# Parity copies of the keys with 32-row score products, and the two halves of the expert evictions exchanged between ScalarE and VectorE

### What is the reference?

```python
def ffn(x):                       # 16 experts, 4 chosen per token, width 256
    top_val, top_idx = top_k(x @ router_weight.T + router_bias, 4)
    router_scores = scatter(softmax(top_val), top_idx)
    gate_up = einsum('th,ehd->etd', x, gate_up_proj) + gate_up_proj_bias[:, None, :]
    gate, up = gate_up[..., ::2], gate_up[..., 1::2]
    gate = minimum(gate, 7.0)
    up = clip(up, -7.0, 7.0)
    glu = gate * sigmoid(gate * 1.702)
    out = einsum('etd,edh->eth', (up + 1.0) * glu, down_proj) + down_proj_bias[:, None, :]
    return (out * router_scores.T[:, :, None]).sum(0)

def attention(q, latent_kv):      # 16 heads of 16, 256 keys, causal
    qh, kh, vh = heads(q @ Wq.T), heads(k), heads(v)     # k, v = latent_kv @ Wkv_expand.T
    scores = where(causal, einsum('bhqd,bhkd->bhqk', qh, kh) / sqrt(16), finfo.min)
    return merge(softmax(scores) @ vh) @ Wout.T
```

### What does the change do?

1. Keys: instead of a copy per head, two copies (even heads and odd heads, the rows of the others zero), for the high and the low part. VectorE makes all four, each of 512 columns; GpSimd makes none.
2. Scores: the product of a pair of heads reads the 32 rows of that pair alone. The masks go first into six banks and start the sums, and the products come in batches of 3, 3 and 2 pairs, interleaved so that neighbours read other rows. The order of TensorE's list is changed to match, and the banks of scores and turns too.
3. Experts: ScalarE evicts the gate as relu(7 - gate) and applies the gelu to 7 minus that. VectorE evicts the up half with the upper limit; the lower limit is in the score product (max, then multiply) and the clip of its own is gone. The scale of the up half goes into the spread scores.
4. Score groups: expert 0 alone, then groups of three, two groups at each of the iterations 2 to 4.

```diff
@@ -43,15 +43,16 @@
 FIRST_SPLIT = 1
 RAW_AT = 11
 GROUP = 3
+GROUPS = [range(0, FIRST_SPLIT)] + [range(i, min(NE, i + GROUP)) for i in range(FIRST_SPLIT, NE, GROUP)]
-KM_FIRST = FIRST_SPLIT + NSPLIT + 2
+KEYS_AT = FIRST_SPLIT + NSPLIT + 1
...
     text = {
         "pe": (
-            "own_spread last_query last_scores own_q last_turn last_values scores.0 scores.1 scores.2 last_column scores.3 "
-            "scores.4 scores.5 last_project scores.6 scores.7 aggregate turn.0 turn.1 turn.2 values.0 turn.3 first.0 values.1 "
+            "own_spread last_query masks.0 last_scores own_q last_turn last_values scores.0 masks.1 scores.1 last_column "
+            "last_project masks.2 scores.2 aggregate turn.0 turn.1 turn.2 values.0 turn.3 first.0 values.1 "
             "turn.4 turn.5 values.2 turn.6 second.0 values.3 values.4 values.5 turn.7 first.1 values.6 values.7 second.1 "
...
         flat = slots[:, :, :].rearrange("p e c -> p (e c)")
-        km = flat[:, 0:NH * SEQ].bitcast(F16).rearrange("p (a h c) -> p a h c", a=2, h=NH)
-        km_experts = -(-NH * SEQ // WE)
-        base = km_experts * WE
+        kpar = flat[:, 0:KT * 2 * SEQ].bitcast(F16).rearrange("p (a k r c) -> p a k r c", a=2, k=KT, r=2)
+        kpar_experts = -(-KT * 2 * SEQ // WE)
+        base = kpar_experts * WE
...
         def score_groups(e):
 
-            return [i for i in range((NE + GROUP - 1) // GROUP) if max(2, 1 + i // 2) == e]
+            return [i for i in range(len(GROUPS)) if 2 + i // 2 == e]
+
+        def group_of(e):
+            return [i for i in range(len(GROUPS)) if e in GROUPS[i]][0]
 
         def over(ap, n=KT):
 
@@ -275,11 +280,14 @@
 
         NP = NH // 2
 
+        BATCH = 3
+        batches = [range(i, min(NP, i + BATCH)) for i in range(0, NP, BATCH)]
+
         def scores_bank(j):
-            return bank[j % 3]
+            return bank[(0, 1, 2, 3, 5, 4, 0, 1)[j]]
 
         def turn_bank(j):
-            return bank[(j + 3) % 4]
+            return bank[(2, 3, 5, 0)[j % 4]]
...
@@ -484,8 +492,7 @@
                 if i >= 2:
 
                     pe.wait_ge(scB_ready, i - 1)
-                for e in range(i * GROUP, min(NE, (i + 1) * GROUP)):
-                    j = e % GROUP
+                for j, e in enumerate(GROUPS[i]):
                     mm = pe.matmul(bank[7 - i % 2][:, j * TC:(j + 1) * TC], pick16[:, e:e + 1].broadcast_to([P, P]), sc16[:, :],
                                    start=True, stop=True)
                 mm.then_inc(scB_mm, 1)
...
-            def scores(j):
+            def masks(b):
+
+                for j in batches[b]:
+                    if j == 3:
+
+                        pe.wait_ge(x2t_ready, 1)
+                    elif j == 4:
+
+                        pe.wait_ge(xn_hi, 1)
+                    elif j == 5:
+
+                        pe.wait_ge(q_ready, 1)
+                    elif j >= 6:
+
+                        pe.wait_ge(p_exp, 2 * (j - 6) + 2)
+                    pe.matmul(scores_bank(j)[:, :], identb[:, :], over(maskb[:, :]), start=True, stop=False)
+
+            def scores(b):
 
                 pe.wait_ge(q_ready, 1)
-                pe.wait_ge(kmhi_ready, NH)
-                pe.wait_ge(kmlo_ready, NH)
-                if j >= 3:
-
-                    pe.wait_ge(p_exp, 2 * j - 4)
-                two = slice(2 * j, 2 * j + 2)
+                pe.wait_ge(kpar_ready, 2 * 2)
                 for n, (kp, qp) in enumerate(((0, 0), (1, 0), (0, 1))):
-                    pe.matmul(scores_bank(j)[:, :], q16[:, qp, 2 * j // HPT, :], km[:, kp, two, :], start=(n == 0), stop=False)
-                pe.matmul(scores_bank(j)[:, :], identb[:, :], over(maskb[:, :]), start=False, stop=True).then_inc(s_mm, 1)
+                    for j in batches[b]:
+                        rows_ = slice(j % 4 * 32, j % 4 * 32 + 32)
+                        mm = pe.matmul(scores_bank(j)[:, :], q16[rows_, qp, j // 4, :], kpar[rows_, kp, j // 4, :, :], start=False, stop=(n == 2))
+                        if n == 2:
+                            mm.then_inc(s_mm, 1)
...
             def turn(j):
 
@@ -558,9 +580,6 @@
                 if j >= 4:
 
                     pe.wait_ge(plo_ready, j - 3)
-                elif j == 0:
-
-                    pe.wait_ge(x2t_ready, 1)
                 else:
 
                     pe.wait_ge(p_exp, 2 * max([i for i in range(NP) if scores_bank(i) is turn_bank(j)]) + 2)
@@ -574,6 +593,9 @@
 
                 pe.wait_ge(plo_ready, j + 1)
                 pe.wait_ge(vlo_ready, 1)
+                if j == 0:
+
+                    pe.wait_ge(p_exp, 12)
                 for hd in (2 * j, 2 * j + 1):
                     terms = three(2)
...
-            def ups(e):
-
-
-                scale = 1 / WS if split(e) else WS
-                act.wait_ge(up_mm, e + 1)
-                if e >= RING:
-
-                    act.wait_ge(h_done, e - RING + 1)
+            def gates(e):
+
+                act.wait_ge(gate_mm, e + 1)
                 for m in range(KT):
-                    act.activation(u[:, e % RING, m, :], bank[2 + e % 2][:, m * TC:(m + 1) * TC], ACT.Identity, scale=scale,
-                                   bias=ub1[:, e, m:m + 1]).then_inc(u_raw, 1)
+                    act.activation(g[:, e % RING, m, :], bank[e % 2][:, m * TC:(m + 1) * TC], ACT.Relu, scale=-1 / WS if split(e) else -1.0,
+                                   bias=gb[:, e, m:m + 1]).then_inc(g_done, 1)
 
             def swishes(e):
-                scale = WS if split(e) else 1.0
+
                 act.wait_ge(g_done, 2 * e + 2)
                 if e >= RING:
 
                     act.wait_ge(h_done, e - RING + 1)
-                act.activation(t[:, e % RING], g[:, e % RING], ACT.Gelu_apprx_sigmoid, scale=1 / scale).then_inc(swish_done, 1)
+                act.activation(t[:, e % RING], g[:, e % RING], ACT.Gelu_apprx_sigmoid, scale=-1.0, bias=limit[:, :]).then_inc(swish_done, 1)
...
             def scores_spread(i):
                 act.wait_ge(scB_mm, i + 1)
-                n = min(NE, (i + 1) * GROUP) - i * GROUP
-                act.activation(scB[:, i * GROUP:i * GROUP + n, :], pairs(bank[7 - i % 2][:, 0:n * TC], n), ACT.Copy,
-                               scale=1 / SS).then_inc(scB_ready, 1)
+                first, n = GROUPS[i][0], len(GROUPS[i])
+                act.activation(scB[:, first:first + n, :], pairs(bank[7 - i % 2][:, 0:n * TC], n), ACT.Copy,
+                               scale=(1 / WS if split(first) else WS) / SS).then_inc(scB_ready, 1)
...
             act.wait_ge(const_ready, 1)
             for e in range(NE + 1):
                 if e < NE:
-                    ups(e)
+                    gates(e)
...
             pool.tensor_tensor(cen0[:, :, :], xT[:, :, :], over(mean0[:, :]), ALU.subtract).then_inc(cen0_ready, 1)
             pool.wait_ge(in_pack, 16)
             early_experts = slice(FIRST_SPLIT, FIRST_SPLIT + NSPLIT)
-            pool.tensor_copy(gb[:, :, :], gub[:, :, 0:2])
-            link("pool", pool, pool.tensor_scalar(ub1[:, :, :], gub[:, :, 2:4], 1.0, WS, ALU.add, ALU.mult))
-            pool.tensor_scalar(gb[:, early_experts, :], gub[:, early_experts, 0:2], WS, None, ALU.mult)
-            pool.tensor_scalar(ub1[:, early_experts, :], gub[:, early_experts, 2:4], 1.0, None, ALU.add).then_inc(const_ready, 1)
+            pool.memset(limit[:, :], GLIM)
+            pool.tensor_scalar(gb[:, :, :], gub[:, :, 0:2], -1.0, GLIM, ALU.mult, ALU.add)
+            link("pool", pool, pool.tensor_scalar(ub1[:, :, :], gub[:, :, 2:4], 1.0, None, ALU.add))
+            pool.tensor_scalar(ub1[:, early_experts, :], gub[:, early_experts, 2:4], 1.0, WS, ALU.add, ALU.mult).then_inc(const_ready, 1)
...
-                if e == KM_FIRST - 1:
+                if e == KEYS_AT:
                     pool.wait_ge(kv_ready, 1)
                     pool.tensor_tensor(k16[:, 1], kT[:, :, :], k16[:, 0], ALU.subtract).then_inc(k_lo, 1)
                     pool.wait_ge(vhi_ready, 1)
                     pool.tensor_tensor(vcols[:, 1, :, :, 0:HD], val64[:, :, :].rearrange("p k (h v) -> p k h v", h=NH), vcols[:, 0, :, :, 0:HD],
                                        ALU.subtract).then_inc(vlo_ready, 1)
-                for hd in range(NH):
-                    if KM_FIRST + hd * (NE - 1 - KM_FIRST) // NH == e:
-
-                        pool.wait_ge(k_lo, 1)
-                        pool.wait_ge(acc_mm, km_experts)
-                        pool.tensor_tensor(km[:, 1, hd, :], k16[:, 1, hd // HPT, :], const("hmask")[:, hd % HPT:hd % HPT + 1].broadcast_to([P, SEQ]),
-                                           ALU.mult).then_inc(kmlo_ready, 1)
...
-            def gates(e):
+            def ups(e):
 
                 scale = WS if split(e) else 1.0
-                dve.wait_ge(gate_mm, e + 1)
+                dve.wait_ge(up_mm, e + 1)
+                if e >= RING:
+
+                    dve.wait_ge(h_done, e - RING + 1)
                 for m in range(KT):
```

(51 more changed lines are left out.)

### What does the profiler show before the change?

How to read it: one execution, slowest core, us unless ns; L and a number is a source line. 1 busy time by engine, 2 the same in 40 slices (tenths; PEclk the granted TensorE clock), 3 DMA queues, 4 the chain that set the end, 5 groups by cost and what they waited for, 6 DMA issues and landing times.

```text
span 133.0 us, 3071 instructions; the slowest of 8 cores (131.1 to 133.0 us)
## 1 busy us (share of the span) xinstructions
PE 112.8 (85%) x1143; PEld 88.2 (66%) x1143; DVE 98.3 (74%) x339; ACT 61.1 (46%) x146; POOL 43.1 (32%) x65
## 2 busy tenths in 40 slices
PE   6899999889989996558599998979999699696930
PEld 1466736649889996558599998766445589474610
DVE  0179996447665599999999987365689989779451
ACT  3108798516785643422446665202077983110200
POOL 3104989820001299999600000020000110117101
PEclk9999999999999999999869999995999999555555
DMA  2999999999999995211623200000000000000001
GB/s 69 160 300 286 336 347 298 342 371 316 342 344 341 337 314 150 79 24 59 150 86 94 68 0 0 0 5 0 0 0 5 2 0 5 5 0 5 0 0 39
DMA packets 5072, 17.56 MB, mean 132 GB/s; under 512 B 705, under 2 KB 1025, under 8 KB 5058
## 3 DMA queue, kind: packets, MB, share of 16 engines
q1 hardware_dynamic: 5058, 17.37, 41.9%
HBM read 17.24 MB, written 0.13 MB: 131 GB/s over the span
## 4 chain that ended last, share of the span: by engine, by line
PE 58%; DVE 23%; issue 11%; POOL 3%; ACT 3%; POOLq 1%; DVEq 0%
PE bank L448 12%; PE bank L330 8%; PE bank L466 8%; DVE chain L1094 4%; PE bank L445 3%; DVE g L1069 2%; PE bank L552 2%; DVE mx L1259 2%; DVE slots L1101 2%; DVE h L1089 2%; PE bank L678 2%; PE bank L570 2%; PE bank L361 2%; PE bank L374 2%; PE bank L377 1%
## 5 line engine op out<-in xcount | busy, mean ns | idle before, releaser
L448 PE MATMUL bank<-xn,slots 128*128 128x129 f32 x208 | 27.0, 285 | 0.0
L448 PEld LDWEIGHTS bank<-xn,slots 128*128 128x128 f32 x208 | 25.7, 201 | 0.0
L466 PE MATMUL bank<-h,slots 128*128 128x129 f32 x104 | 14.3, 284 | 6.4 <-DVE h L1089 6.4
L466 PEld LDWEIGHTS bank<-h,slots 128*128 128x128 f32 x104 | 12.6, 193 | 7.3 <-DVE h L1089 7.3
L789 ACT ACTIVATE t<-g 128x258 f32<-128x258 f32 x16 | 6.7, 417 | 19.9 <-DVE g L1069 19.9
L330 PE MATMUL bank<-ones 128*128 128x512 f16 x41 | 14.0, 485 | 1.5 <-POOL mhalf L891 1.2
L1069 DVE TENSOR_SCALAR g<-bank,gb 128x129 f32<-128x129 f32 x32 | 9.7, 344 | 4.6 <-PE bank L448 3.2
L1094 DVE SCALAR_TENSOR_TENSOR chain<-stage,chain 128x512 f16<-128x512 f32 x13 | 11.4, 892 | 0.7 <-ACT chain L817 0.7
L972 POOL TENSOR_TENSOR crstd<-cvar,mhalf 128x1 f32<-128x1 f32 x5 | 2.7, 548 | 28.0 <-DVE cvar L1196 28.0
L961 POOL TENSOR_TENSOR slots<-k,pack 128x256 f16<-128x256 f16 x16 | 11.5, 756 | 0.0
L780 ACT ACTIVATE u<-bank,ub 128x129 f32<-128x129 f32 x32 | 9.8, 358 | 0.9 <-PE bank L448 0.8
(11 more groups left out here) (257 smaller groups left out, 230.4 us busy)
## 6 DMA issues: line engine op xcount, KB each, us to landing
slots<-in_experts SPq DMA_DIRECT2D x16, 768.0 KB, 18.5
stage<-in_chain SPq DMA_DIRECT2D x13, 256.0 KB, 4.0
pack<-in_pack SPq DMA_DIRECT2D x1, 607.0 KB, 8.4
late<-in_late SPq DMA_DIRECT2D x1, 256.0 KB
xT<-in_xT SPq DMA_DIRECT2D x1, 129.0 KB, 2.3
wkv<-in_wkv SPq DMA_DIRECT2D x1, 128.0 KB, 3.2
out_x<-slots SPq DMA_DIRECT2D x1, 128.0 KB, 1.8
ctx<-in_ctx SPq DMA_DIRECT2D x1, 96.2 KB, 2.3
```

The source lines that it names most:

```text
L448: mm = pe.matmul(o, w32(e, which, kt, m), xn[:, kt, :], start=(kt == 0), stop=(kt == KT - 1))
L466: mm = pe.matmul(o, w32(e, 2, kt, m), h[:, e % RING, kt, :], start=False, stop=(last and m == kt == KT - 1))
```

### How fast was the old version?

| what | before |
|---|---|
| time, median of 3 runs | 134.99 us (134.91 to 135.03) |
| profiled execution: time, span of its slowest core | 134.83 us, 133.0 us |
| spans of the 8 cores | 131.1 to 133.0 us |
| busy PE, DVE, ACT, POOL | 112.8, 98.3, 61.1, 43.1 us |
| first product of expert 0, last down product ended | 30.2 us, 84.2 us |
| 52 to 62 us: busy PE, DVE, ACT, POOL | 7.11, 10.00, 3.42, 10.00 us |
| granted clock of 64 to 69.5 us, of 82 to 88, of 88 to 93.2 | 0.69, 1.00, 0.67 |
| granted clock of 93 to 112 us, of 112 to 133 | 1.00, 0.53 |
| chain of waits: 8 down products (L466) at 64.68 us, at 69.27 us | 1.45 us, 0.89 us |
| VectorE alone: one eviction, score product, gelu product | 0.34, 0.42, 0.42 us |
| one chain operation of VectorE, 52.8 to 58 us, fastest | 1.04 to 1.12 us, 0.68 us |
| first maximum, last bias of the maxima ended (VectorE, 8 pairs) | 95.27 us, 103.46 us |
| nb, the bias after each maximum | 0.17 us |
| PE busy of 93 to 103 us | 9.78 us |

### What did the forecast say?

TensorE paces the experts at 2.68 us each, except from 47 to 65 us, where VectorE falls behind; maxima and exponentials pace attention. Gains 5.0 + 1.9 + 0.5 + 0.6 - 0.5 = 7.5 us give 127.5 us, range 125.0 to 130.8.

### What happened to the run time?

Change in run time: -6.2%.

The changed kernel takes 126.53 us (median) against 135.01 us before. The ratio is 0.9385 with a 95% interval of 0.9319 to 0.9451: faster by 6.2%. The profiled execution took 126.65 us, its slowest core's span is 124.6 us, and the eight spans lie between 121.8 and 124.6 us.

What follows compares the result with a forecast made beforehand.

Steps and rivals of the forecast that it cites:

- 5.0 of the 6.4 us of waits return: Expert loop: with VectorE's work per expert below TensorE's 2.68 us, TensorE gets back 5.0 of its 6.4 us waiting for h.
- 1.9 us from the dip of TensorE's clock after the starvation: Expert loop: TensorE's slow stretch after the starvation, at granted clock 0.69, should vanish, giving 1.9 us.
- 0.5 us from the score groups: Expert loop: the thinner score groups were to give about 0.5 us.
- 0.6 us in the attention stretch: Attention stretch: VectorE's maxima and ScalarE's exponentials set the pace; last_x3 no longer meets the gap at 98.2 us, about 0.6 us.
- 0.5 us charged for a clock that falls earlier in the tail: Tail: TensorE does less work in the attention stretch, so its clock may fall earlier; 0.5 us charged as an average.
- The rival way: ScalarE's serial gate work stalls TensorE at each expert, tail at half clock from 103 us: about 137 us; slower 0.05.

### Why was the prediction right, and which of its terms were off?

The forecast was 127.5 us in a range of 125.0 to 130.8, faster; measured were 126.53 us against 135.01. The direction, the range and the mechanism in the expert loop held. Of the sizes several were off, and they partly cancelled, so that the total came so close is in part luck: the expert loop was to give 7.4 us and gave 9.0, the attention stretch 0.6 and gave 1.5, and the tail was to cost 0.5 and cost 1.8.

**The main cause is that VectorE no longer holds up TensorE in the expert loop.** Before, TensorE waited 6.4 us for the products h that VectorE makes, nearly all of it between 47 and 65 us; now it waits 0.4 us, and the loop (from expert 0's first product to VectorE's first operation behind the experts) fell from 54.1 to 45.1 us. VectorE was late for two reasons, of which the larger, by little, is that GpSimd's sixteen key copies ran beside it and slowed it. Leaving these copies out of the kernel before, and nothing of VectorE's work, shortened the loop to 47.6 us and the kernel to 130.0 us (mean of two executions, against 134.7). Putting sixteen such copies, read by nobody, back into the changed kernel brought the wait to 2.9 us, the loop to 48.2 us and the time to 129.03 us (mean of three, against 126.80). Beside GpSimd the same VectorE operations take 831 instead of 419 ns (product with the router scores), 1,115 instead of 683 ns (chain operation), 639 instead of 302 ns (key copy).

**The other reason is VectorE's own work, and the two don't add.** With VectorE's key copies alone left out the kernel took 131.44 us (loop 50.1). With the exchanged evictions and the merged clip alone it took 131.54 us (median of three), loop 49.4. With the parity keys and the 32-row scores alone the loop was 47.2 us. The whole change with GpSimd's copies put back has a loop of 48.2 us; a core of the kernel before without the clock dip has 53.1. So cutting VectorE's work is worth 4.9 us while GpSimd copies and 2.5 us when it doesn't (47.6 to 45.1), and leaving GpSimd's copies out is worth 5.5 us and 3.1 us. Each takes a share of the same 6.4 us of waits, and none can bring TensorE below its own 1.79 + 0.89 us per expert, which is where the changed kernel now runs.

**Term: 5.0 of the 6.4 us of waits return.** It was 6.0. The prediction counted some iterations with key copies as still too long for VectorE; in the changed kernel VectorE even waits 3.8 us for ScalarE's half of the chain work.

**Term: 1.9 us from the dip of TensorE's clock after the starvation.** On the core read, TensorE's two fp32 groups of the loop shrank by 2.1 us in busy time (27.0 to 25.6 and 14.3 to 13.6 us). But that is not what the dip cost: four cores of the kernel before had a granted clock of 1.00 from 62 to 70 us, and their loop was shorter by only 1.0 us (53.1 against 54.1). One reason shows in the trace: TensorE waited 6.8 us for h there, not 6.4, since VectorE was behind anyway. As a gain in time the term was too large by 0.9 us.

**Term: 0.5 us from the score groups.** Between 34 and 38 us TensorE is now busy 4.00 instead of 3.44 us. With 6.0 and 2.1 the loop's 9.0 us leave 0.9 for this and smaller waits.

**Term: 0.6 us in the attention stretch.** It was 1.5. The maxima now run from 85.77 to 93.25 us, 7.48 us instead of 8.19: this 0.7 is the term as forecast, VectorE without a gap. The other 0.8 lies ahead of the scores and was not foreseen. On the core read the clock was 0.67 before (88 to 93.2 us) and is 1.00 now (80 to 88 us), so that the last token's scores take 0.82 instead of 1.45 us and the q product 1.12 instead of 1.46. Three cores of the kernel before had a clock of 1.00 there too, and they took 10.5 us from x2, the activation after the experts, to the first maximum; the slowest core took 11.1, and all eight of the changed kernel take 10.3. So 0.6 of the 0.8 us is the clock and 0.2 the rest, such as the masks off the path. With the masks first the clock was 1.00 in that stretch on all eight cores, and on the four read with the parity keys and the 32-row scores alone; that the early mask products keep it up is likely, but nothing isolated them.

**Term: 0.5 us charged for a clock that falls earlier in the tail.** The mechanism was right, the size was the step that failed: on the slowest core it cost 1.8 us. While VectorE's maxima set the pace, the 32-row scores leave TensorE busy only 2.20 of the 4 us from 88, the granted clock falls to 0.57 and 0.50, four turns take 0.95 instead of 0.49 us on the chain of waits, and the stretch behind the maxima grows from 29.5 to 31.4 us. With 23 products that nothing reads put into the gaps that stretch was 29.3 us and the kernel took 124.4 and 125.3 us. The loss does not fall on all cores alike: it is 1.2 to 1.9 us on five cores and nothing on three, 0.9 us on average. Core 5 of the changed kernel had its clock back at 96 us and a span of 121.8 us. The prediction charged an average, and the metric is the slowest core.

**The rival way, slower through ScalarE's serial gate eviction and gelu and a tail at half clock,** came in its second half only, as the term above. ScalarE waited 10.8 us for the gate products, so it kept up.

The Trainium skill, in "SBUF — State Buffer", section "Who interferes with whom", says that a VectorE instruction with two SBUF inputs contends with a GpSimd instruction that reads SBUF, and that one with at most one SBUF input, outside the 2-port modes, does not. The traces agree: the score product and the chain operation, with two SBUF inputs, are slowed (831 against 419 ns, 1,115 against 683), and the eviction from PSUM is not (339 against 343). The key copy has one SBUF input and is slowed too (639 against 302 ns); in which mode it ran, no run here shows.

### What carries over to other kernels?

When an engine looks full, compare the mean of one operation with its fastest in the same trace: 831 against 419 ns means that half of that operation's time is contention, and moving work off the neighbour can pay as much as cutting the engine's own. Work that several engines wait for should be added up only down to the next limit (here TensorE's 2.68 us per expert). A change that empties TensorE in a stretch bound by another engine can cost its clock in the stretch behind it; look at the granted clock behind it on the slowest core, and try a few products that nothing reads in the gaps.

### What did the runs show of the hardware?

- Nine products of 32 rows and 512 columns, on three different strips of rows in turn, took 0.82 us, as three of 128 rows did before. One after another, at a third of 0.82 us each, nine would have taken some 2.5 us (an estimate), so the strips worked at the same time; the first maximum starts at 85.77 us, as soon as they end. The Trainium skill, "TensorE: Matmul & The Clock Gate", section "Part 3: Packing small matmuls — row/col tiling", has matmuls run concurrently in one array this way, which these rows agree with. Six products on two strips (the last batch) took 0.82 us too.
- Beside GpSimd's fp16 copies VectorE's fp16 key copies of one tensor input are slowed about as much as the score product with two: 698 against 344 ns for 512 columns, 833 against 419.
- A GpSimd instruction on a single partition holds VectorE up as well. In the changed kernel a score product, which takes 0.42 us elsewhere, started 0.13 us after such an instruction and ended 0.29 us after it (in the kernel before without GpSimd's copies a gelu product took 1.38 us in the same way):

```profile
51.93 1.22 POOL L977 TENSOR_TENSOR rows<-rows 1x512 f16<-1x512 f32 x1
52.06 1.38 DVE L1090 SCALAR_TENSOR_TENSOR u<-u,scB 128x258 f32<-128x258 f32 x1
```

- In one execution of one program the stretch from 92 to 96 us has a granted clock of 0.57 on core 0 and 0.70 on core 5, the next 4 us 0.50 and 1.00: cores that do the same work lose the clock for different lengths of time, and spans spread from 121.8 to 124.6 us. With the gaps filled they spread from 121.9 to 122.4.
